# Gates of the delta rule computed inside the delta stage's programs instead of in a stage of their own

## The chip, the cores and the metric

The kernel runs on one core of one Trainium2 chip. The metric is device time in microseconds (us) of one execution; lower is better. The engines are named as in the profile: PE (matrix products; PEld is its weight load), DVE (vector), ACT (scalar functions), POOL (general purpose) and SP, which here only starts transfers.

## What is computed

Two transformer blocks in float32 on a batch of 2 sequences of 512 tokens, 256 wide: a gated delta rule and a small mixture of experts, then attention and a larger mixture of experts. The change touches only the first layer, the delta rule, which has 16 key heads and 32 value heads of 128. Cut to what matters:

```python
mixed = silu(causal_conv1d(x @ w_qkv, conv_w))      # 4 taps
q, k, v = split(mixed); q, k = l2norm(q), l2norm(k)
beta = sigmoid(x @ w_b)                             # one number per token and value head
g = -exp(A_log) * softplus(x @ w_a + dt_bias)       # one number per token and value head
for t in tokens:                                    # state S, 128x128 per value head
    S = S * exp(g[t]); delta = (v[t] - k[t] @ S) * beta[t]
    S = S + outer(k[t], delta); core[t] = q[t] @ S
out = rmsnorm(core) * norm_weight * silu(x @ w_z) @ w_out
```

The numbers `g` and `beta` are the gates. They are needed for all heads and are made once, from the normalised input.

## The kernel before, in words

`build` runs stages one after the other. Each stage is a block with one program per engine; between two blocks every engine waits for all the others. The first stage, `phase_norm`, loads the input, normalises it and turns it (`xnT`). The second, `phase_gates`, makes the gates of all heads. The third, `phase_delta`, does the delta rule, head after head; experts and attention follow.

`phase_gates` is one chain. PE multiplies `xnT` with the two gate weights (L242). DVE computes softplus by a polynomial and the sigmoid in single steps, each of which waits for the one before it (L289 to L323; ACT gives the exponentials at L261 to L265), and splits `g` into a high and a low part, `hi` and `lo`. PE sums these over the tokens of a chunk of 128 (L248 to L256). ACT copies one of the sums for a transfer to DRAM (L267, `gt_rows`) and exponentiates the others (L269 to L275). All per-head numbers end in one tile, `sc`.

`phase_delta` has its order of work written out by hand. `ORDER` is a list of step names. One pass over the list is a window; the number of plus signs behind a name is the number of windows by which that step lags, so that one window holds steps of up to four heads. Each engine runs the steps that it has a function for, in the order of the list. The steps of the first head that matter here:

- SP loads the head's weights `dr_wh` (L571), waits until POOL has cleared eleven buffers (L644 to L655), and then loads the gate rows `dr_rows` (L603).
- PE makes four products of `xnT` with `dr_wh` (steps `conv1`, `conv0`, `conv3`, `conv2`, L1122), each into one of four banks `dr_pp`.
- ACT takes the first tap of a product (`conv_r`, L763), DVE adds three more (`tapa`, `tapb`, `tapc`, L903), and ACT applies silu (L776). PE then turns the result (`queries`, L1130; `keys`, L1137).
- DVE copies the head's part of `sc` to `dr_hs` (`scal`, L896). POOL subtracts it from the gate rows (`gap`, L698 and L700, one per chunk), and ACT exponentiates that (`dexp`, L818).

Of the kernel before, what the change touches and what calls it, by code (L numbers as in the profile page):

```python
# [21 lines left out]
P = 128  # L22
# [22 lines left out]
NKIND = 7  # L45
# [156 lines left out]
def phase_gates(k, sc, sc_rows):  # L202


    nc = k.nc
    N = NT * HV
    with ExitStack() as ctx:
# [7 lines left out]
        ea = sb("ea", [P, HV])
        a, absa, e, den, s, s2, poly, sp_, g = (sb(n, [P, NT, HV]) for n in
                                                ("a", "absa", "e", "den", "s", "s2", "poly", "sp", "g"))
        bcl, eb, eb1, sg = (sb(n, [P, NT, HV]) for n in ("bcl", "eb", "eb1", "sg"))
        gs, up, hi, lo, emlo = (sb(n, [P, HK, CH * U]) for n in ("gs", "up", "hi", "lo", "emlo"))
        ps_ab = ctx.enter_context(nc.psum_tensor("gt_ps_ab", [P, NT, 2 * HV], F32))  # L220
        ps_cum = [ctx.enter_context(nc.psum_tensor(f"gt_ps_cum{i}", [P, 512], F32)) for i in range(5)]
        proj, chain, split, cum, rows, exps, ea_ready, e_ready, absd, bneg, eb_ready = (
            sem(n) for n in ("proj", "chain", "split", "cum", "rows", "exps", "ea_ready",
                             "e_ready", "absd", "bneg", "eb_ready"))
# [2116 lines left out]
```

## Time and profile before

| | |
|---|---|
| median of 3 runs | 1501.79 us (1500.82 to 1502.82) |
| the profiled execution | 1502.76 us, of which 1501.0 us are its span |
| PE busy | 1394.7 us, 93% of the span |
| DVE, ACT, POOL busy | 73%, 53%, 50% |
| mean granted clock of PE | 0.98 of full speed |

Busy time is the union of an engine's instructions in the profiled execution. A start time counts from the first instruction of the span. In rows of the timeline, the bracket at the end of a row is the time that the engine had been idle, and what ended that.

### The profile page before, as it was taken

Reading aid. Unit: us, or ns where it says so; the run is one execution under the profiler, and the core shown is the slowest. Engines: PE = TensorE matmul, PEld = TensorE weight load, DVE = VectorE, ACT = ScalarE, POOL = GpSimd, SP = SyncE. Lnnn points to the kernel's source line nnn. Section 1 sums busy time; section 2 is a strip of 40 time slices with the busy share of each in tenths; the row PEclk is TensorE's granted clock in tenths of the full one; section 3 lists DMA queues with packets and bytes.
Section 4 is the critical chain, followed back from the end, with each engine's and each line's share of the span. In section 5 each row is a group of like instructions: output and inputs, shape, how many; then the busy total and the mean of one; then the engine's idle time right before and its main releaser. Section 6 shows DMA issues by size and latency. Waiting matters only on the chain. (4 is left out here: it accounts for less than half of the span.)

```text
span 1501.0 us, 30933 instructions
## 1 busy us (share of the span) xinstructions
PE 1394.7 (93%) x10224; PEld 1024.7 (68%) x10224; DVE 1092.6 (73%) x2693; ACT 795.3 (53%) x2335; POOL 751.6 (50%) x1035
## 2 busy tenths in 40 slices
PE   3679999999999999999999999998799889988996
PEld 2347787787877777778777787777655455556674
DVE  4579789897898978989789898896454556744445
ACT  0647757677586775867758677574311035521121
POOL 0536666756667567575675756754500022324132
PEclk9999999999999999999999999999999999997999
DMA  1220211202122021221221212201011092001413
GB/s 42 82 69 23 56 33 49 73 23 56 34 53 68 22 57 40 45 70 22 56 45 48 62 23 56 41 23 21 1 67 42 11 343 67 2 1 53 138 53 116
DMA packets 128652, 82.14 MB, mean 55 GB/s; under 512 B 92304, under 2 KB 110992, under 8 KB 128496
## 3 DMA queue, kind: packets, MB, share of 16 engines
q1 hardware_dynamic: 125152, 72.93, 17.9%
q0 software_dynamic: 2256, 6.18, 1.2%
q8 instruction: 85, 1.39, 0.4%
q10 hardware_dynamic: 1088, 1.05, 0.2%
q14 instruction: 71, 0.58, 0.1%
HBM read 62.38 MB, written 17.74 MB: 53 GB/s over the span
## 5 line engine op out<-in xcount | busy, mean ns | idle before, releaser
L903 DVE SCALAR_TENSOR_TENSOR dr_acc<-dr_pp,dr_wh,dr_acc 128x509 f32<-128x509 f32 (+2 forms) x384 | 277.7, 744 | 67.9 <-ACT dr_acc L763 61.9
L1122 PE MATMUL dr_pp<-xnT,dr_wh 128*128 128x512 f32 x512 | 240.5, 603 | 12.1 <-DMA dr_wh<-in_w_head 5.4
L718 POOL TENSOR_TENSOR dr_ds<-dr_dl,dr_hs 128x512 f32<-128x512 f32 x48 | 50.6, 1054 | 226.9 <-ACT dr_dl L866 226.9
L1122 PEld LDWEIGHTS dr_pp<-xnT,dr_wh 128*128 128x128 f32 x512 | 93.4, 192 | 95.5 <-issue 75.7
L763 ACT ACTIVATE dr_acc<-dr_pp,dr_wh 128x512 f32<-128x512 f32 x128 | 86.4, 691 | 104.8 <-PE dr_pp L1122 99.1
L1277 PE MATMUL dr_pp<-dr_wo,xn 128*128 128x256 f32 x512 | 123.0, 384 | 4.1 <-issue 4.1
L1154 PE MATMUL dr_pp<-dr_wh,xnT 128*128 128x256 f32 x512 | 119.0, 381 | 0.0
L1277 PEld LDWEIGHTS dr_pp<-dr_wo,xn 128*128 128x128 f32 x512 | 94.5, 192 | 21.7 <-issue 11.4
L1154 PEld LDWEIGHTS dr_pp<-dr_wh,xnT 128*128 128x128 f32 x512 | 95.5, 191 | 12.8 <-issue 1.0
L730 POOL TENSOR_TENSOR xn<-xn,dr_zs 128x512 f32<-128x512 f32 x64 | 81.6, 1274 | 43.9 <-DVE xn L1097 43.9
L874 ACT ACTIVATE xn<-xn 128x128 f32<-128x128 f32 x256 | 75.9, 305 | 39.7 <-DVE xn L1097 37.5
L925 DVE TENSOR_TENSOR dr_vtok<-dr_pp,dr_vsc 128x512 f32<-128x512 f32 x64 | 43.9, 685 | 64.4 <-PE dr_pp L1144 64.4
L700 POOL TENSOR_TENSOR dr_dT<-dr_dT,cst 128x512 f32<-128x512 f32 x64 | 81.5, 1273 | 5.0
L698 POOL TENSOR_TENSOR dr_dT<-dr_rows,dr_hs 128x512 f32<-128x512 f32 x64 | 66.5, 1040 | 33.0 <-DVE dr_hs L896 23.5
L706 POOL TENSOR_TENSOR dr_dT<-dr_dT,cst 128x512 f32<-128x512 f32 x64 | 80.6, 1270 | 0.0
L750 POOL TENSOR_TENSOR xn<-xn,dr_fac 128x512 f32<-128x512 f32 x64 | 76.1, 1189 | 7.1
L179 POOL TENSOR_TENSOR rstd<-ln_in,mhalf 128x8 f32<-128x8 f32 x4 | 6.6, 1646 | 143.1 <-DVE ln_in L162 143.1
L1982 POOL TENSOR_SCALAR_AFFINE_SELECT at_pT<-at_pT 128x128 f32<-128x128 f32 x128 | 35.1, 292 | 81.9 <-ACT at_pT L2140 80.2
L2187 DVE CUSTOM_DVE_ANT_0 at_u<-at_u,at_mask 128x512 f32<-128x512 f32 (+3 forms) x128 | 58.5, 525 | 22.0 <-PE at_u L2034 21.0
L866 ACT ACTIVATE dr_dl<-dr_pA 128x512 f32<-128x512 f32 x64 | 38.7, 604 | 66.7 <-PE dr_pA L1239 66.5
L1690 ACT ACTIVATE so_sil<-so_gup 128x176 f32<-128x176 f32 x47 | 14.9, 317 | 103.6 <-PE so_gup L1613 103.6
L1250 PEld LDWEIGHTS dr_pB<-dr_dl,dr_dT 128*128 128x128 f32 x512 | 67.2, 191 | 3.3
(291 smaller groups left out, 3606.1 us busy)
## 6 DMA issues: line engine op xcount, KB each, us to landing
dr_rows<-gt_rows SPq DMA_DIRECT2D x64, 256.0 KB, 3.8
dr_wh<-in_w_head SPq DMA_DIRECT2D x16, 776.0 KB, 5.9
ex_w<-in_moe SPq DMA_DIRECT2D x18, 608.0 KB, 13.0
dr_wo<-in_w_out SPq DMA_DIRECT2D x16, 256.0 KB, 2.8
dr_sorted_x<-ex_zero SPq DMA_DIRECT2D x1, 3999.0 KB, 30.0
so_xt<-dr_sorted_x SPq DMA_DIRECT2D x3, 1032.0 KB, 10.6
m_w<-in_moe SPq DMA_DIRECT2D x8, 384.0 KB, 3.1
dr_blocks_l<-dr_nl SPq DMA_DIRECT2D x128, 16.0 KB, 1.7
```

Source lines behind the costliest of these rows:

```text
L698: pool.tensor_tensor(d, rows[p][:], over(hs[s][:, GRID, units(c)], 2, P), ALU.subtract).then_inc(s_gap, 1)
L700: pool.tensor_tensor(d, d, over(k.c(C_SIGN), 1, U), ALU.mult).then_inc(s_gap, 1)
L706: pool.tensor_tensor(d, d, over(k.c(C_LE), 1, U), ALU.mult).then_inc(s_am, 1)
L730: pool.tensor_tensor(core[:].rearrange("p (b v) d -> p b v d", b=B), o[:].rearrange("p (b v) d -> p b v d", b=B), z, ALU.mult).then_inc(s_ ...
L750: pool.tensor_tensor(core[:], core[:], over(fac[:], 2, DH), ALU.mult).then_inc(s_core, 1)
L763: act.activation(acc[q][:], flat(ps), ACT.Identity, scale=wh[at.ps][:, tap:tap + 1]).then_inc(s_first[q], 1)
L874: act.activation(osq[:, u], o[:, u], ACT.Square, accum_out=ss[:, u:u + 1]).then_inc(s_ss, 1)
L903: ins = dve.scalar_tensor_tensor(acc[q][:, back:], flat(ps)[:, 0:S - back], wh[at.ps][:, col:col + 1], acc[q][:, back:], ALU.mult, ALU.add)
L1122: mm = pe.matmul(flat(ps), wh[at.ps][:, w0:w0 + P], k.xnT[:, kt, b * S:(b + 1) * S], start=(kt == 0), stop=(kt == KT - 1))
L1154: mm = pe.matmul(ps[:, 2 * a:2 * a + 2].rearrange("p a b -> p (a b)"), k.xnT[:, kt, n * P:(n + 1) * P], wh[at.ps][:, w0:w0 + REP * DH], st ...
L1250: mm = pe.matmul(pB[:, u], dT[at.s][:, c, u], dl[:, u], start=True, stop=True)
L1277: mm = pe.matmul(ps[:, 2 * b:2 * b + 2].rearrange("p a b -> p (a b)"), cT[:, REP * b + w], wo[s][:, w], start=(w == 0), stop=(w == REP - 1))
```

## The change

`phase_gates` is gone. A class `Gates` holds its semaphores and buffers, and the same instructions stand in the programs of `phase_delta`. The products with the gate weights, the exponentials of the inputs and the DVE chain stand at the head of the programs. Three new names in `ORDER`, used in one window alone, place the rest: `gcum` (the sums over tokens, PE), `gexp` (the copy and the exponentials, ACT) and `scalf` (the last two steps of the gates and the copy to `dr_hs` for the first head, DVE). Most values of the gates lie in the two buffers `dr_zs`, which the stage itself writes later, and the products and sums in banks `dr_pI`, `dr_pA` and `dr_pB`. SP starts the first head's weights before the norm weight, and the transfer of the gate rows stands behind the weights and the wait for the cleared buffers.

```diff
-def phase_gates(k, sc, sc_rows):
...
+class Gates:
...
+        n = NT * HV
+        room = [t[:].rearrange("p n v d -> p (n v d)")[:, n * i:n * (i + 1)] for t in lent for i in range(8)]
+        (self.a, self.absa, self.e, self.den, self.s, self.s2, self.poly, self.sp, self.g, self.bcl, self.eb) = (
+            t.rearrange("p (n h) -> p n h", n=NT) for t in room[0:11])
+        self.gs, self.up, self.hi, self.lo, self.emlo = (t.rearrange("p (h q) -> p h q", h=HK) for t in room[11:16])
+        self.eb1, self.sg = (sb(n, [P, NT, HV]) for n in ("eb1", "sg"))
+        self.rows_sb = sb("rows_sb", [P, 2, P])
+        flat = [t[:].rearrange("p a b -> p (a b)") for t in banks]
+        self.ps_ab = flat[0].rearrange("p (n h) -> p n h", n=NT)
+        self.ps_rows = flat[1][:, 0:n]
+        self.ps_sums = [None, flat[2][:, 0:n], flat[3][:, 0:n], flat[0][:, 0:n], flat[1][:, 0:n]]
...
 ORDER = """
-tapa1+ conv0+ conv_r0+ tapb1+ am2++ conv3+ core_r3+++ tapc1+ conv2+ scaty++ tapa0+ silu1+ project3+++ tapb0+ gap2+
+tapa1+ conv0+ conv_r0+ gexp+ tapb1+ am2++ conv3+ core_r3+++ tapc1+ scalf+ conv2+ gcum+ scaty++ tapa0+ silu1+ project3+++ tapb0+ gap2+
...
+ONCE = ("gcum", "gexp", "scalf")
...
-    return [(w - LAG[name], name) for name in WINDOW if 0 <= w - LAG[name] < HK]
+    return [(w - LAG[name], name) for name in WINDOW if 0 <= w - LAG[name] < (1 if stem(name) in ONCE else HK)]
...
+        sc = sb("sc", [P, HK, NKIND, CH * U])
+        gt = Gates(k, ctx, (pI[0], pI[1], pA, pB), zs)
...
+            load_w(w_head_dram[0:1], 0)
             sp.dma_start(nw[:], norm_w_dram.rearrange("(p a) -> p a", a=1)).then_inc(s_nw, 16)
-            load_w(w_head_dram[0:1], 0)
             load_w(w_head_dram[1:2], 1)
             load_wo(w_out_dram[0:1], 0)
             sp.wait_ge(s_zero, N_ZERO)
+            sp.wait_ge(gt.rows, 1)
+            sp.dma_start(k.rows_dram.rearrange("(a h) c (u j) -> (h c u) a j", a=2, u=U), gt.rows_sb[:]
+                         ).then_inc(k.s_rows, 16)
...
+            def gexp(at):
+
+                act.wait_ge(gt.cum, 1)
+                act.activation(gt.rows_sb[:].rearrange("p a j -> p (a j)"), gt.ps_rows, ACT.Copy).then_inc(gt.rows, 1)
+                act.wait_ge(gt.cum, 2)
+                act.activation(sc[:, :, EGC, :], gt.sums(1), ACT.Exp).then_inc(gt.exps, 1)
+                act.wait_ge(gt.cum, 3)
+                act.activation(gt.emlo[:], gt.sums(2), ACT.Exp, scale=-1.0).then_inc(gt.exps, 1)
+                act.activation(sc[:, :, ELO, :], gt.sums(2), ACT.Exp).then_inc(gt.exps, 1)
+                for i, kind in ((3, ESFX), (4, ETOT)):
+                    act.wait_ge(gt.cum, i + 1)
+                    act.activation(sc[:, :, kind, :], gt.sums(i), ACT.Exp).then_inc(gt.exps, 1)
+
+            act.wait_ge(k.s_gates, 48)
+            act.activation(gt.ea[:], k.alog[:], ACT.Exp).then_inc(gt.ea_ready, 1)
+            act.wait_ge(gt.absd, 1)
+            act.activation(gt.e[:], gt.absa[:], ACT.Exp, scale=-1.0).then_inc(gt.e_ready, 1)
+            act.wait_ge(gt.bneg, 1)
+            act.activation(gt.eb[:], gt.bcl[:], ACT.Exp, scale=-1.0).then_inc(gt.eb_ready, 1)
...
+            dve.wait_ge(gt.proj, 1)
+            link(dve.tensor_tensor(gt.a[:], gt.ps_ab[:, :, HV:], over(k.dtb[:], 1, NT), ALU.add))
...
+            spread(sc[:, :, BETA, :], gt.sg).then_inc(gt.spread, 1)
+
+            def scalf(at):
+
+                dve.wait_ge(gt.exps, 1)
+                dve.tensor_copy(sc[:, :, GRID, :], gt.sums(1)).then_inc(gt.spread, 1)
+                dve.wait_ge(gt.exps, 2)
+                dve.wait_ge(gt.spread, 1)
+                dve.tensor_tensor(sc[:, :, BETAV, :], sc[:, :, BETA, :], gt.emlo[:], ALU.mult).then_inc(gt.spread, 1)
+                dve.wait_ge(gt.exps, 5)
+                dve.wait_ge(gt.spread, 3)
+                dve.tensor_copy(hs[at.ps][:], sc[:, at.PH]).then_inc(s_hs, 1)
+
             def scal(at):

                 s, h = at.ps, at.PH
+                if h == 0:
+                    return
...
+            def gcum(at):
+
+                pe.wait_ge(gt.split, 1)
+                for a in range(2):
+                    mm = pe.matmul(gt.ps_rows[:, a * P:(a + 1) * P], gt.hi[:, a * HK // 2:(a + 1) * HK // 2], k.c(C_LE),
+                                   start=True, stop=True)
+                mm.then_inc(gt.cum, 1)
+                pe.matmul(gt.sums(1), k.c(C_LE), gt.hi[:], start=True, stop=True).then_inc(gt.cum, 1)
+                pe.wait_ge(gt.split, 2)
+                pe.matmul(gt.sums(2), k.c(C_LE), gt.lo[:], start=True, stop=True).then_inc(gt.cum, 1)
+                for i, m in ((3, C_GT), (4, C_ONES)):
+                    if i == 4:
+                        pe.wait_ge(gt.rows, 1)
+                    pe.matmul(gt.sums(i), k.c(m), gt.hi[:], start=True, stop=False)
+                    pe.matmul(gt.sums(i), k.c(C_ONES), gt.lo[:], start=False, stop=True).then_inc(gt.cum, 1)
+
+            pe.wait_ge(k.s_gates, 48)
+            for n in range(NT):
+                for kt in range(KT):
+                    mm = pe.matmul(gt.ps_ab[:, n, :], k.xnT[:, kt, n * P:(n + 1) * P], k.w_ab[:, kt, :],
+                                   start=(kt == 0), stop=(kt == KT - 1))
+            mm.then_inc(gt.proj, 1)
...
-        with nc.sbuf_tensor("sc", [P, HK, NKIND, CH * U], F32) as sc, \
-                nc.sbuf_tensor("sc_rows", [P, 2, P], F32) as sc_rows:
-            with nc.sbuf_tensor("w_ab", [P, KT, 2 * HV], F32) as k.w_ab, nc.sbuf_tensor("dtb", [P, HV], F32) as k.dtb, \
-                    nc.sbuf_tensor("alog", [P, HV], F32) as k.alog:
-                phase_norm(k, "n0", tuple(d[n] for n in ("in_x", "in_cst", "in_w_ab", "in_dt_bias", "in_a_log",
-                                                         "in_router0", "in_router_bias")))
-                phase_gates(k, sc, sc_rows)
-            phase_delta(k, sc, d["in_w_head"], d["in_w_out"], d["in_norm_w"])
+        with nc.sbuf_tensor("w_ab", [P, KT, 2 * HV], F32) as k.w_ab, nc.sbuf_tensor("dtb", [P, HV], F32) as k.dtb, \
+                nc.sbuf_tensor("alog", [P, HV], F32) as k.alog:
+            phase_norm(k, "n0", tuple(d[n] for n in ("in_x", "in_cst", "in_w_ab", "in_dt_bias", "in_a_log",
+                                                     "in_router0", "in_router_bias")))
+            phase_delta(k, d["in_w_head"], d["in_w_out"], d["in_norm_w"])```

On PE, at the start of the stage, before (`gt_ps_ab` takes the products with the gate weights, `gt_ps_cum` the sums, `dr_pp` the first head's products):

```order
L242 MATMUL gt_ps_ab<-w_ab,xnT 128x64 x16
L248 MATMUL gt_ps_cum0<-cst,gt_hi 128x128 x2
L251 MATMUL gt_ps_cum1<-gt_hi,cst 128x256
L253 MATMUL gt_ps_cum2<-gt_lo,cst 128x256
L255 MATMUL gt_ps_cum3<-gt_hi,cst 128x256
L256 MATMUL gt_ps_cum3<-gt_lo,cst 128x256
```

and of the change, on the same engine at the same place (the sums now read `dr_zs1`):

```order
L1287 MATMUL dr_pI0<-w_ab,xnT 128x64 x16
L1109 MATMUL dr_pp0<-xnT,dr_wh0 128x512 x2
L1109 MATMUL dr_pp1<-xnT,dr_wh0 128x512 x2
L1109 MATMUL dr_pp2<-xnT,dr_wh0 128x512 x2
L1109 MATMUL dr_pp3<-xnT,dr_wh0 128x512 x2
L1272 MATMUL dr_pI1<-cst,dr_zs1 128x128 x2
L1275 MATMUL dr_pA<-dr_zs1,cst 128x256
L1277 MATMUL dr_pB<-dr_zs1,cst 128x256
```

The eight products of the first head have moved from behind the gates' sums to a place between the gate products and the sums.

On DVE, from the end of the gate chain on, before (the three L903 rows are the three taps of one product):

```order
L323 RECIPROCAL gt_sg<-gt_eb1 128x256
L312 COPY sc<-gt_sg 128x16x4x2 x2
L326 COPY sc<-gt_ps_cum1 128x16x16
L329 TENSOR_TENSOR sc<-sc,gt_emlo 128x16x16
L207 UNCONDITIONAL_BRANCH
L887 UNCONDITIONAL_BRANCH
L896 COPY dr_hs0<-sc 128x112
L903 SCALAR_TENSOR_TENSOR dr_acc1<-dr_pp0,dr_wh0,dr_acc1 128x511
L903 SCALAR_TENSOR_TENSOR dr_acc1<-dr_pp0,dr_wh0,dr_acc1 128x510
L903 SCALAR_TENSOR_TENSOR dr_acc1<-dr_pp0,dr_wh0,dr_acc1 128x509
```

and of the change:

```order
L860 RECIPROCAL gt_sg<-gt_eb1 128x256
L849 COPY dr_sc<-gt_sg 128x16x4x2 x2
L890 SCALAR_TENSOR_TENSOR dr_acc1<-dr_pp0,dr_wh0,dr_acc1 128x511
L890 SCALAR_TENSOR_TENSOR dr_acc1<-dr_pp0,dr_wh0,dr_acc1 128x510
L890 SCALAR_TENSOR_TENSOR dr_acc1<-dr_pp0,dr_wh0,dr_acc1 128x509
L866 COPY dr_sc<-dr_pA 128x16x16
L869 TENSOR_TENSOR dr_sc<-dr_sc,dr_zs1 128x16x16
L872 COPY dr_hs0<-dr_sc 128x112
L890 SCALAR_TENSOR_TENSOR dr_acc0<-dr_pp1,dr_wh0,dr_acc0 128x511
```

The end of a block (the two branches) is gone from between the gates and the taps, and the first three taps have moved ahead of the last three steps of the gates.

On ACT, the exponentials of the gates and the first work of the stage, before:

```order
L265 ACTIVATE gt_eb<-gt_bcl 128x256
L267 ACTIVATE sc_rows<-gt_ps_cum 128x256
L269 ACTIVATE sc<-gt_ps_cum 128x16x16
L271 ACTIVATE gt_emlo<-gt_ps_cum 128x256
L272 ACTIVATE sc<-gt_ps_cum 128x16x16
L275 ACTIVATE sc<-gt_ps_cum 128x16x16 x2
L207 UNCONDITIONAL_BRANCH
L755 UNCONDITIONAL_BRANCH
L763 ACTIVATE dr_acc<-dr_pp,dr_wh 128x512 x2
L776 ACT_TABLE_LOAD
L776 ACTIVATE dr_kq<-dr_acc 128x512
```

and of the change:

```order
L810 ACTIVATE dr_zs<-dr_zs 128x256
L671 ACTIVATE dr_acc<-dr_pp,dr_wh 128x512 x2
L795 ACTIVATE gt_rows_sb<-dr_pI 128x256
L797 ACTIVATE dr_sc<-dr_pA 128x16x16
L799 ACTIVATE dr_zs<-dr_pB 128x256
L800 ACTIVATE dr_sc<-dr_pB 128x16x16
L803 ACTIVATE dr_sc<-dr_pI 128x16x16 x2
L684 ACT_TABLE_LOAD
L684 ACTIVATE dr_kq<-dr_acc 128x512
```

The first taps of the first two products have moved ahead of the gates' copy and exponentials.

## Rows read from the trace of the kernel before

**Rows 1.** page, parts 1 and 2: busy time; the granted clock in 40 slices

```profile
PE 1394.7 (93%) x10224; PEld 1024.7 (68%) x10224; DVE 1092.6 (73%) x2693; ACT 795.3 (53%) x2335; POOL 751.6 (50%) x1035
...
PEclk9999999999999999999999999999999999997999
```

**Rows 2.** timeline of the gates: start us, us, engine, line, what, count, idle

```profile
18.90 7.06 PE L242 MATMUL gt_ps_ab<-w_ab,xnT 128*128 128x64 f32 x32 [0.94 <-PEq L132]
...
25.99 0.42 DVE L289 TENSOR_TENSOR gt_a<-gt_ps_ab,dtb 128x256 f32<-128x256 f32 x1 [8.16 <-PE gt_ps_ab L242]
...
36.85 1.22 PE L248 MATMUL gt_ps_cum<-cst,gt_hi 128*128 128x128 f32 x4 [10.90 <-DVE gt_hi L318]
...
38.11 0.38 ACT L267 ACTIVATE sc_rows<-gt_ps_cum 128x256 f32<-128x256 f32 x1 [10.45 <-PE gt_ps_cum L248]
...
39.28 0.36 DVE L312 COPY sc<-gt_sg 128x128 f32<-128x128 f32 x2
...
39.56 0.42 DVE L326 COPY sc<-gt_ps_cum 128x256 f32<-128x256 f32 x1
...
40.23 0.43 DVE L329 TENSOR_TENSOR sc<-sc,gt_emlo 128x256 f32<-128x256 f32 x1 [0.26 <-ACT gt_emlo L271]
...
41.85 0.38 ACT L275 ACTIVATE sc<-gt_ps_cum 128x256 f32<-128x256 f32 x1 [0.48 <-PE gt_ps_cum L256]
```

**Rows 3.** timeline of the delta stage's start, same columns

```profile
42.51 0.12 POOL L644 MEMSET dr_c_rqa<- 128x16 f32 x1 [29.69 <-POOLq L207]
...
42.54 1.98 DVE L896 COPY dr_hs<-sc 128x112 f32<-128x112 f32 x1 [1.88 <-PEq L207]
...
42.64 1.81 POOL L647 MEMSET dr_X<- 128x2048 f32 x1
...
42.87 0.90 SPq L571 DMA_DIRECT2D dr_wh<-in_w_head  x2
...
47.25 8.74 PE L1122 MATMUL dr_pp<-xnT,dr_wh 128*128 128x512 f32 x16 [5.43 <-DMA dr_wh<-in_w_head]
...
47.58 0.12 POOL L655 MEMSET dr_T<- 128x16 f32 x1
...
47.73 7.72 SPq L603 DMA_DIRECT2D dr_rows<-gt_rows  x4
...
51.66 8.88 DVE L903 SCALAR_TENSOR_TENSOR dr_acc<-dr_pp,dr_wh,dr_acc 128x511 f32<-128x511 f32 x12 [7.14 <-ACT dr_acc L763]
...
51.67 1.04 POOL L698 TENSOR_TENSOR dr_dT<-dr_rows,dr_hs 128x512 f32<-128x512 f32 x1 [3.96 <-DMA dr_rows<-gt_rows]
...
54.02 1.04 POOL L698 TENSOR_TENSOR dr_dT<-dr_rows,dr_hs 128x512 f32<-128x512 f32 x1
```

**Rows 4.** timeline of ACT in the first head, same columns

```profile
56.24 0.63 ACT L776 ACTIVATE dr_kq<-dr_acc 128x512 f32<-128x512 f32 x1 [0.15 <-DVE dr_acc L903]
...
58.98 0.63 ACT L818 ACTIVATE dr_dT<-dr_dT 128x512 f32<-128x512 f32 x1
...
60.51 0.64 ACT L818 ACTIVATE dr_dT<-dr_dT 128x512 f32<-128x512 f32 x1
```

**Rows 5.** line L896: count, shortest, median and longest ns, first and last start

```profile
L896 DVE COPY dr_hs<-sc x16: 206/208/1978, 42.5 to 968.9; 128x112 f32<-128x112 f32 x16
```

**Rows 6.** transfers from 0 to 90 us: issues, KB, median us to landing

```profile
gt_rows<-sc_rows SPq DMA_DIRECT2D x1, 128.0 KB, 1.8
```

**Rows 7.** by stretch: us, busy PE, PEld, DVE, ACT, POOL, clock, DMA share, GB/s

```profile
49.00:50.00 1.00, 1.00 (x3) 0.36 (x2) 0.00 (x0) 0.00 (x0) 0.00 (x0) 0.50 0.73 260
```

**Rows 8.** timeline of PE later in the first head

```profile
63.24 0.63 PE L1137 MATMUL dr_pp<-cst,dr_kq 128*128 128x128 f32 x4 [3.88 <-ACT dr_kq L776]
...
64.56 1.09 PE L1137 MATMUL dr_pp<-cst,dr_kq 128*128 128x128 f32 x4 [0.69 <-ACT dr_kq L776]
...
73.51 1.98 PE L1122 MATMUL dr_pp<-xnT,dr_wh 128*128 128x512 f32 x4 [1.24 <-DVE dr_acc L903]
...
79.63 3.78 PE L1122 MATMUL dr_pp<-xnT,dr_wh 128*128 128x512 f32 x4 [4.14 <-DVE dr_dT L946]
```

More of the change, by code:

```diff
@@ L888, in _, with link @@
         def _(dve):
+            done = [0]
+            def link(ins):
+                done[0] += 1
+                ins.then_inc(gt.chain, 1)
+                dve.wait_ge(gt.chain, done[0])
+            dve.wait_ge(gt.proj, 1)
+            link(dve.tensor_tensor(gt.a[:], gt.ps_ab[:, :, HV:], over(k.dtb[:], 1, NT), ALU.add))
+            dve.scalar_tensor_tensor(gt.absa[:], gt.a[:], -1.0, gt.a[:], ALU.mult, ALU.max).then_inc(gt.absd, 1)
+            dve.tensor_scalar(gt.bcl[:], gt.ps_ab[:, :, 0:HV], -80.0, None, ALU.max).then_inc(gt.bneg, 1)
@@ new lines, in _ @@
+            dve.wait_ge(gt.e_ready, 1)
+            link(dve.tensor_scalar(gt.den[:], gt.e[:], 2.0, None, ALU.add))
+            link(dve.reciprocal(gt.s[:], gt.den[:]))
+            link(dve.tensor_tensor(gt.s[:], gt.s[:], gt.e[:], ALU.mult))
+            link(dve.tensor_tensor(gt.s2[:], gt.s[:], gt.s[:], ALU.mult))
+            terms = 9
+            link(dve.tensor_scalar(gt.poly[:], gt.s2[:], 2.0 / (2 * terms + 1), None, ALU.mult))
+            for n in range(terms - 1, 0, -1):
+                link(dve.scalar_tensor_tensor(gt.poly[:], gt.poly[:], 2.0 / (2 * n + 1), gt.s2[:], ALU.add, ALU.mult))
@@ new lines, in _, with spread @@
+            link(dve.scalar_tensor_tensor(gt.poly[:], gt.poly[:], 2.0, gt.s[:], ALU.add, ALU.mult))
+            link(dve.scalar_tensor_tensor(gt.sp[:], gt.a[:], 0.0, gt.poly[:], ALU.max, ALU.add))
+            dve.wait_ge(gt.ea_ready, 1)
+            link(dve.scalar_tensor_tensor(gt.g[:], gt.sp[:], -1.0, over(gt.ea[:], 1, NT), ALU.mult, ALU.mult))
+            def spread(to, src):
+                for b in range(B):
+                    dst = to.rearrange("p h (c b v) -> p b h c v", c=CH, b=B)[:, b]
+                    ins = dve.tensor_copy(dst, src[:, b * CH:(b + 1) * CH, :].rearrange(
+                        "p c (h v) -> p h c v", v=REP))
+                return ins
@@ L1279, in project @@
                 mm.then_inc(s_full, 1)
-            run(pe, {"conv": conv, "queries": queries, "keys": keys, "vals": vals, "gate": gate,
+            def gcum(at):
[18 more added lines that the diff above has]
+            mm.then_inc(gt.proj, 1)
+            run(pe, {"gcum": gcum, "conv": conv, "queries": queries, "keys": keys, "vals": vals, "gate": gate,
                      "gram": gram, "v": v, "y": y, "recall": recall, "recallq": recallq,
```

132 lines of the change are left out of this document (22 added, 110 removed).

## The prediction, made before the change was run

> **What bounds the kernel now.** I read the page first. PE is busy for 93% of the span and its granted clock is full in nearly every slice [rows 1], so over the whole kernel PE decides. That is an average, and the change lies in the first 60 us, so I read the timeline from 0 to 60 us next. The gates are one chain there [rows 2]. PE makes the gate products from 18.90 to 25.96. DVE then works without a gap from 25.99 until 39.64, where the copies of `beta` end (39.28 + 0.36). PE joins at 36.85 for the sums, after 10.90 us of waiting, and ACT ends the stage at 42.23 (41.85 + 0.38). Only then does the delta stage begin, on all engines at about 42.5 [rows 3]: the clears on POOL (idle for 29.69 us before them), the start of the weight transfers, and the first product at 47.25, for which PE waited 5.43 us on the weights. The first tap on DVE starts at 51.66. So from the last gate step on DVE (40.23 + 0.43 = 40.66) to the first tap, DVE has 11.0 us in which it does one copy. What bounds this stretch is order: two groups of work that do not need each other, one behind the other. Behind the taps, ACT is the engine to watch [rows 4]: its silu at 56.24 waited 0.15 us for a tap, and its exponentials of the first two chunks run at 58.98 and 60.51.
>
> **What moves, and what it costs.** No product, exponential or DVE step of the gates is removed. One block end is. I lay the same durations out again from 18.9 us, the start of the gates' stage, which is now the start of the delta stage.
>
> *PE.* The gate products keep their place and end at 25.96. The weights are asked for at once. Before, they were asked for from 42.87 on and the first product ran at 47.25 [rows 3], 4.4 us later; so they are there by about 23.3, ahead of the end of the gate products. The four head products (16 passes, 8.74 us) then end at 25.96 + 8.74 = 34.7. The sums need `hi`, which is ready at 36.85 as before, so PE is 2.1 us early and the sums are where they were.
>
> *ACT.* The first two `conv_r` follow the products, near 30 us, and are done long before the sums. The copy for the gate rows stays at 38.11 and the last exponential ends at 42.23.
>
> *DVE.* The chain ends at 39.64 as before. Now come three taps of 0.74 us (12 took 8.88), to 41.9; then the three last steps of the gates, 0.42 and 0.43 [rows 2] and the copy to `dr_hs`, and the fourth tap. The first two of these steps end at 42.8, so the wait for the last exponential (42.23) costs nothing.
>
> The copy to `dr_hs` is a choice. It took 1.98 us in the first head, and 0.21 us is the median of all sixteen [rows 5]. The long one began at 42.54 and ended at 44.52, just behind the first large clear on POOL, 42.64 to 44.45 [rows 3]. The Trainium skill, "SBUF — State Buffer", section "Who interferes with whom", says that DVE and GpSimd share one pair of ports as an exclusive lock, that plain copies and `tensor_scalar` can need it, and that the one that comes second stands still until the first is through. The trace agrees, with 1.98 against 0.21 us. That rule speaks against a change that puts the gate chain into the programs that also clear buffers, for the chain has such steps. By the rows the clears last from 42.51 to 47.70, 5.2 us [rows 3]; started at 18.9 they end at 24.1, 1.9 us before the chain begins. So I take 0.21 us, as POOL then stands waiting; 1.98 us is the other end, and would take 1.8 us off the gain.
>
> With 0.21 and about 0.1 for hand-overs, `dr_hs` is ready at 43.1 and the fourth tap starts there. Before, it started at 51.66 + 3 x 0.74 = 53.88. **The fourth tap, and what hangs on it, is 10.8 us earlier.** (The first three taps are 12.0 us earlier; the 1.1 us of gate steps between are given back.)
>
> *Does the rest follow?* The silu of the first product has its taps at 41.9 and its ACT at 42.23 plus a table load; the silu at 56.24 waits for the sixth tap, so it comes at 45.4. The two exponentials would come at 48.2 and 49.7. They need POOL's `gap` steps, and POOL moves less. The gate rows are copied at 38.49; the transfer to DRAM lands 1.8 us after its start [rows 6], and the loads behind it took 3.9 us until POOL could start (47.73 to 51.67 [rows 3]). With issue time that is 44.5 for the first `gap`, 7.2 us earlier than before. A chunk takes 2.35 us (51.67 to 54.02), so two chunks are done at 46.9 and 49.2, in time for 48.2 and 49.7, the second by 0.5 us. This is the tightest place. Each further us by which the rows land late takes up to one off.
>
> *Clock.* After the products PE idles, and its clock can fall or rise at other places than before. At 49 to 50 us the granted clock was 0.50, that is 1.2 GHz [rows 7], 2 us after a wait of 5.43 us; the later slow groups also follow waits [rows 8]: four turns took 1.09 us instead of 0.63, and the two products at 79.63 took 3.78 us where those at 73.51 took 1.98. If both slow groups ran at full clock, 0.46 + 1.80 = 2.3 us more could be gained; if their fast twins turned slow, as much could be lost. I take none, and keep both ends. Code and transfers behind the first head are as before, and the first product of the second head starts from events that all shift, so I carry the 10.8 us to the end.
>
> **The sum.** 1502.76 - 10.8 = 1492.0 us for the profiled execution. That one stood 0.97 us above the median of its runs, so the median should be 1501.79 - 10.8 = **1491.0 us**; with the clock's two ends 1488.7 to 1493.3. A measurement of this kernel tells about 0.2%, 3 us, from no change.
>
> **Rivals.**
>
> - *Slow products ahead of the sums.* PE's queue now has the head products ahead of the sums. If all 16 passes ran at the rate of the slow four (3.78 us), they took 15.1 us and ended at 41.1; the sums, the exponentials and `dr_hs` would be 4.2 us late. `dr_hs` then waits for ACT until 46.4, the fourth tap starts at 46.7, and the gain is 7.2 us: 1494.6. For it: the stage's products begin slow in the trace. Against: they reached full speed within 8.74 us from an idle start, and here PE comes from 7 us of work.
> - *The clears lie over the chain.* If POOL came 1.9 us or more late, the chain's copies and `tensor_scalar` steps would stand behind the clears, by up to 5.2 us: gain 5.6, 1496.2. Against: POOL has nothing else to do, and began with the block at 42.51.
> - *The time is taken back.* The shift would have to meet a wait that does not move. I find none in the first head: its transfers are started by its own steps. If there is one (a row load that keeps its time, say), the time stays within 1499 to 1504.
> - *Slower: the weights come late.* PE reaches the products ahead of the sums, so all gates stand behind the transfer of the first head's weights. If that lands at 28.1 or later, the products end after 36.85 and every further us delays the sums, `dr_hs` and the taps. The gain is gone at about 39 us, 20 us after the start of the transfer, and behind that the kernel is slower: landing at 43 would give 1506. For it: two weight loads and `dr_wo` share the queue. Against: it took 4.4 us with the same company.
>
> **Chances.** The forecast with either turn of the clock 0.83, slow products 0.05, clears 0.03, taken back 0.06, slower 0.03. The likeliest case alone spans 1488.7 to 1493.3. The range also takes in the slow products and a little of a better clock: 1487.5 to 1495.5, which leaves out about 2 in 10. Faster 0.91, same 0.06, slower 0.03.
>
> **What the next profile would show.** Right: head products start on PE at about 26 and end before 36.9; DVE's gate chain has no gaps from 26.0 to 39.6; the clears on POOL end near 24; the copy to `dr_hs` takes 0.2 us and ends near 43.1; the fourth tap starts there; `gap` starts near 44.5; ACT's second chunk exponential comes near 49.7 without a wait for POOL; and the first product of the second head is about 11 us earlier. Wrong: a DVE gate step of over 1 us that took 0.3, sums that wait for PE's own products, exponentials that wait for `gap`, or a shift that is 11 us in the first head and smaller at its end.

## The result, and the profile after

| | median, us | runs |
|---|---|---|
| before | 1501.69 | 4, 1500.82 to 1502.82 |
| changed | 1486.13 | 4, 1484.95 to 1488.81 |

The ratio is 0.9898 (95% interval 0.9881 to 0.9916). The gain is 15.6 us, where 10.8 were forecast, and the median lies 1.4 us under the range of 1487.5 to 1495.5. The profiled execution took 1485.15 us with a span of 1483.4 us.

The page of the changed kernel, parts 1 and 2, answers to [rows 1]:

```profile
PE 1388.1 (94%) x10224; PEld 1016.8 (69%) x10224; DVE 1090.7 (74%) x2693; ACT 796.1 (54%) x2335; POOL 751.9 (51%) x1035
...
PEclk9899999999999999999999999999999999998998
```

The counts are the same, so no work was removed. But PE was busy for 6.6 us less. Equal instructions in less busy time mean a faster pace, and that is the first sign that not all of the gain comes from the order of the work.

The timeline of the changed kernel (start us, us, engine, line, what, count, idle) answers to [rows 2 to 4, 8]:

```profile
19.02 4.81 PE L1287 MATMUL dr_pI<-w_ab,xnT 128*128 128x64 f32 x32 [0.94 <-PEq L132]
...
23.62 9.43 PE L1109 MATMUL dr_pp<-xnT,dr_wh 128*128 128x512 f32 x16
23.86 0.42 DVE L826 TENSOR_TENSOR dr_zs<-dr_pI,dtb 128x256 f32<-128x256 f32 x1 [5.91 <-PE dr_pI L1287]
24.00 0.12 POOL L563 MEMSET dr_T<- 128x16 f32 x1
...
34.73 0.71 PE L1272 MATMUL dr_pI<-cst,dr_zs 128*128 128x128 f32 x4 [1.68 <-DVE dr_zs L855]
...
37.16 0.36 DVE L849 COPY dr_sc<-gt_sg 128x128 f32<-128x128 f32 x2
...
37.44 2.31 DVE L890 SCALAR_TENSOR_TENSOR dr_acc<-dr_pp,dr_wh,dr_acc 128x511 f32<-128x511 f32 x3
...
38.07 0.38 ACT L803 ACTIVATE dr_sc<-dr_pI 128x256 f32<-128x256 f32 x1 [0.48 <-PE dr_pI L1282]
...
40.51 0.22 DVE L872 COPY dr_hs<-dr_sc 128x112 f32<-128x112 f32 x1
...
40.65 6.65 DVE L890 SCALAR_TENSOR_TENSOR dr_acc<-dr_pp,dr_wh,dr_acc 128x511 f32<-128x511 f32 x9
41.07 1.04 POOL L606 TENSOR_TENSOR dr_dT<-dr_rows,dr_hs 128x512 f32<-128x512 f32 x1 [16.94 <-DMA dr_rows<-gt_rows]
...
47.27 0.64 ACT L726 ACTIVATE dr_dT<-dr_dT 128x512 f32<-128x512 f32 x1
...
65.86 3.67 PE L1109 MATMUL dr_pp<-xnT,dr_wh 128*128 128x512 f32 x4 [4.01 <-DVE dr_dT L933]
```

The order is the one that was forecast. The head products (L1109) run beside DVE's gate chain and end at 33.05, before the sums (L1272) at 34.73. The clears end at 24.12, 0.26 us behind the first step of the gate chain (23.86), which took the same 0.42 us as before. The copy to `dr_hs` takes 0.22 us, not the 1.98 of [rows 5], and the fourth tap follows at 40.65. The second exponential, at 47.27, waited for nobody. One row is not as forecast: the gate products took 4.81 us and not 7.06 as in [rows 2], and ended at 23.83.

So the stretch is best measured from the end of the gate products to the fourth tap. Before, that is 25.96 to 53.88, 27.92 us. Here it is 23.83 to 40.65, 16.82 us. The difference is 11.1 us. The other 6.5 us of the 17.6 by which the spans differ (1501.0 - 1483.4) lie elsewhere.

### The profile page after: what moved, and what is told of

It is laid out like the page before. It is cut to its first block and busy times, and to the rows that moved or that the text cites. A ratio compares the mean times of both kernels' runs of the same rounds, so it can differ in the third digit from the quotient of the medians.

```text
span 1483.4 us, 30922 instructions
## 1 busy us (share of the span) xinstructions
PE 1388.1 (94%) x10224; PEld 1016.8 (69%) x10224; DVE 1090.7 (74%) x2693; ACT 796.1 (54%) x2335; POOL 751.9 (51%) x1035
## 5 line engine op out<-in xcount | busy, mean ns | idle before, releaser
L890 DVE SCALAR_TENSOR_TENSOR dr_acc<-dr_pp,dr_wh,dr_acc 128x509 f32<-128x509 f32 (+2 forms) x384 | 277.9, 744 | 59.9 <-ACT dr_acc L671 53.9
L1109 PE MATMUL dr_pp<-xnT,dr_wh 128*128 128x512 f32 x512 | 243.6, 610 | 4.6 <-DVE dr_dT L933 4.0
L1109 PEld LDWEIGHTS dr_pp<-xnT,dr_wh 128*128 128x128 f32 x512 | 94.7, 195 | 88.9 <-issue 77.2
L671 ACT ACTIVATE dr_acc<-dr_pp,dr_wh 128x512 f32<-128x512 f32 x128 | 86.5, 692 | 98.3 <-PE dr_pp L1109 92.5
L1141 PE MATMUL dr_pp<-dr_wh,xnT 128*128 128x256 f32 x512 | 119.5, 382 | 0.0
L1141 PEld LDWEIGHTS dr_pp<-dr_wh,xnT 128*128 128x128 f32 x512 | 96.0, 192 | 12.9 <-issue 1.0
L606 POOL TENSOR_TENSOR dr_dT<-dr_rows,dr_hs 128x512 f32<-128x512 f32 x64 | 66.7, 1043 | 45.0 <-DVE dr_hs L883 24.9
L179 POOL TENSOR_TENSOR rstd<-ln_in,mhalf 128x8 f32<-128x8 f32 x4 | 6.6, 1646 | 140.8 <-DVE ln_in L162 140.8
```

Of the source, the lines that this page charges most:

```text
L606: pool.tensor_tensor(d, rows[p][:], over(hs[s][:, GRID, units(c)], 2, P), ALU.subtract).then_inc(s_gap, 1)
L671: act.activation(acc[q][:], flat(ps), ACT.Identity, scale=wh[at.ps][:, tap:tap + 1]).then_inc(s_first[q], 1)
L890: ins = dve.scalar_tensor_tensor(acc[q][:, back:], flat(ps)[:, 0:S - back], wh[at.ps][:, col:col + 1], acc[q][:, back:], ALU.mult, ALU.add)
L1109: mm = pe.matmul(flat(ps), wh[at.ps][:, w0:w0 + P], k.xnT[:, kt, b * S:(b + 1) * S], start=(kt == 0), stop=(kt == KT - 1))
L1141: mm = pe.matmul(ps[:, 2 * a:2 * a + 2].rearrange("p a b -> p (a b)"), k.xnT[:, kt, n * P:(n + 1) * P], wh[at.ps][:, w0:w0 + REP * DH], st ...
```

## The experiments

No experiment leaves out a part of the computation. Some add products of constants, which write to a bank that is overwritten later. "The changed kernel's 16 runs" are those of the result and of its four repeats; their mean is 1487.55 us, from 1484.31 to 1491.48. The 58 runs of the kernel before that were timed beside these experiments have a mean of 1500.76, from 1493.9 to 1506.57. The difference of the two means is 13.2 us, with a 95% interval of 11.7 to 14.7; with the two single runs of the kernel before below, it is 13.1. So some 2 of the first 15.6 us were the luck of four runs on each side. A figure with ± behind it is such a difference of means with its 95% interval.

### The same two kernels again

No edit; only new executions.

> The kernel before again, unchanged, for a second profile. Theory clock: the gate products take anything between 4 and 7.1 us, and the stages behind the delta rule differ by some us from the first profile where the granted clock falls at other places. Rival: 7.06 us again, within 0.1 us.

> The changed kernel again, unchanged. In its first profile the gate products on PE took 4.81 us where they took 7.06 us before, and the first head ran 13.5 us earlier where 10.8 us were forecast. Theory clock: the gate products ran partly at full clock by chance, so their time differs from execution to execution, between about 4 and 7.1 us, and the shift of the first head with it, between 10.8 and 13.5 us; the times spread over some 4 us, median 1485 to 1490 us. Rival: something in the changed kernel makes the gate products faster (another bank, another place); they take 4.8 us in every profile, and the first head is 13.5 us earlier each time.

> The kernel before unchanged, for a third profile. Two profiles so far spent about 41 us at half the granted clock after 1040 us, three profiles of the changed kernel 41, 37 and 27 us, and the one with 41 us (same gate products of 7.06 us too) was 11.3 us shorter than the kernel before, as the forecast says. Theory clock: the rest of the measured 14 us is stretches of half clock that the changed kernel often and the kernel before seldom escapes; this profile shows about 41 us again and a span near 1500 to 1501 us. Rival: the stretches are spread as widely in the kernel before, and it shows 27 to 35 us with a span of 1494 to 1498 us.

> The changed kernel unchanged, for a third profile. Theory clock: from the end of the gate products to the fourth tap it takes 16.8 us again, within 0.2 (28.0 and 28.4 in the two profiles of before); what differs from the other two profiles lies in stretches where the granted clock falls elsewhere, and the span is 1483 to 1489 us. Rival: the 16.8 us differ too, by over 1 us.

> The changed kernel unchanged, for a fourth profile. Theory clock: from the end of the gate products to the fourth tap 16.8 us; the span follows the gate products (4.6 to 7.1 us) and the time at half clock after 1030 us, within 1 us of 1489.7 less what both are shorter than 7.06 and 41 us (half of the second counted). Rival: the span does not follow these two.

> The changed kernel unchanged, for more times and a fifth profile. So far ten times average 1487.9 us, 47 of the kernel before about 1501 us, 13 us apart, where profiles of equal time at half clock behind 1020 us lie 10.1 to 11.3 us apart. Theory chance: the late half clock falls on either kernel alike and the gap shrinks towards 11 us as times are added, median 1488 to 1490.5 us. Theory place: the changed kernel reaches the late stages at another distance from the last change of the clock, escapes half clock there more often, and the gap stays 13 to 14 us, median 1486 to 1488 us.

`after_again` gave 1488.25 us (ratio 0.9905, 0.989 to 0.9921), `after_more` 1486.89 (0.9911, 0.9888 to 0.9935). One run each: `after_third` 1491.48, `after_fourth` 1489.59, `before_again` 1501.54, `before_third` 1496.25. The gate products took 4.61 us in `before_again` and 7.06 in `before_third`. Of the four repeats of the changed kernel, in the order of the list, they took 5.11, 7.06, 7.06 and 4.65. So their pace is no property of either kernel. The median of `after_more` lies where its expectation put it if the late clock depends on when the late stages are reached (1486 to 1488), and under what it gave for chance (1488 to 1490.5). For `before_third` the rival of its expectation came true (span 1494.5 us).

That allows a comparison like for like. `after_third` is a trace of the changed kernel with gate products of 7.06 us, as in the trace of before. Its timeline:

```profile
18.78 7.06 PE L1287 MATMUL dr_pI<-w_ab,xnT 128*128 128x64 f32 x32 [0.94 <-PEq L132]
...
25.63 8.85 PE L1109 MATMUL dr_pp<-xnT,dr_wh 128*128 128x512 f32 x16
...
42.52 0.22 DVE L872 COPY dr_hs<-dr_sc 128x112 f32<-128x112 f32 x1
42.66 6.65 DVE L890 SCALAR_TENSOR_TENSOR dr_acc<-dr_pp,dr_wh,dr_acc 128x511 f32<-128x511 f32 x9
43.40 1.04 POOL L606 TENSOR_TENSOR dr_dT<-dr_rows,dr_hs 128x512 f32<-128x512 f32 x1 [19.53 <-DMA dr_rows<-gt_rows]
...
86.60 7.13 PE L1109 MATMUL dr_pp<-xnT,dr_wh 128*128 128x512 f32 x16 [1.31 <-ACT dr_zs L721]
...
1332.45 1.64 POOL L179 TENSOR_TENSOR rstd<-ln_in,mhalf 128x8 f32<-128x8 f32 x1 [17.62 <-DVE ln_in L162]
...
1357.35 1.21 POOL L1594 DMA_INDIRECT dr_sorted_x<-ex_rows,so_pos  x1 [23.26 <-DVE so_pos L1786]
```

The last three rows are marks far behind the change: the second head's first products, the last normalisation, and the first gather for the large mixture of experts. The same marks in the kernel before:

```profile
97.75 7.13 PE L1122 MATMUL dr_pp<-xnT,dr_wh 128*128 128x512 f32 x16 [1.29 <-ACT dr_zs L813]
...
1343.54 1.64 POOL L179 TENSOR_TENSOR rstd<-ln_in,mhalf 128x8 f32<-128x8 f32 x1 [17.62 <-DVE ln_in L162]
...
1368.44 1.21 POOL L1584 DMA_INDIRECT dr_sorted_x<-ex_rows,so_pos  x1 [23.27 <-DVE so_pos L1776]
```

And in the first trace of the changed kernel:

```profile
84.36 7.03 PE L1109 MATMUL dr_pp<-xnT,dr_wh 128*128 128x512 f32 x16
...
1326.98 1.64 POOL L179 TENSOR_TENSOR rstd<-ln_in,mhalf 128x8 f32<-128x8 f32 x1 [15.91 <-DVE ln_in L162]
...
1350.23 1.21 POOL L1594 DMA_INDIRECT dr_sorted_x<-ex_rows,so_pos  x1 [21.61 <-DVE so_pos L1786]
```

| mark | before to `after_third` | before to the first trace after |
|---|---|---|
| second head | 11.15 | 13.39 |
| last normalisation | 11.09 | 16.56 |
| first gather | 11.09 | 18.21 |
| end of the span | 11.3 | 17.6 |

In the middle column the shift is made in the first head and stays. In the right one 2.24 us more are there at the second head. Of these, 2.01 are there at the fourth tap (42.66 - 40.65): the gate products were 2.25 us shorter (7.06 - 4.81) and began 0.24 us later. Another 4.2 come by the end, nearly all behind 1010 us (the shift is 13.56 there), where the two kernels do the same.

Equal gate products are not enough for like for like. `after_fourth` has 7.06 us too, and the same 23.88 us from their start to the fourth tap (42.92 - 19.04) as `after_third` (42.66 - 18.78). But the end of its first head is longer:

```profile
79.81 7.76 PE L1141 MATMUL dr_pp<-dr_wh,xnT 128*128 128x256 f32 x24
...
88.28 7.03 PE L1109 MATMUL dr_pp<-xnT,dr_wh 128*128 128x512 f32 x16
```

These 24 products took 5.34 us in `after_third` and 5.35 in each of the three traces of the kernel before. The granted clock was 0.50 here from 80 to 84 us, and 1.00 in `after_third` from 78 to 86. From the fourth tap to the second head it is 45.36 us instead of 43.94, 1.4 more. With a start 0.26 us later (19.04 against 18.78), the shift against before at the second head is 9.47 us (97.75 - 88.28) and not 11.15. In the other three traces of the changed kernel they took 6.55, 7.68 and 6.42 us. The expectation of `after_fourth` missed: from the gate products and some 31 us at half clock in the late stages it asked for a span near 1484.6 us, and the span was 1487.8; these 1.7 us are about half of the miss. That of `after_third` held for the stretch (16.82 us) and missed the span by 0.7 us.

The rows by stretch show the granted clock in the late stages (us, busy PE, clock, DMA share, GB/s). The kernel before:

```profile
1320.00:1400.00 80.00, 70.11 (x324) 0.87 0.19 63
```

The same kernel in `before_third`:

```profile
1320.00:1400.00 80.00, 67.75 (x327) 0.94 0.24 79
```

The changed kernel in `after_third`, the stretch 10 us earlier:

```profile
1310.00:1390.00 80.00, 70.11 (x323) 0.87 0.21 68
```

Its first trace, 14 us earlier:

```profile
1306.00:1386.00 80.00, 70.01 (x339) 0.91 0.24 78
```

Before and `after_third` have the same 0.87 there and lie 11.1 us apart. `before_third` is the same program as before and had more of this stretch at full clock. Its gather came at 1362.62 instead of 1368.44 and its span was 1494.5 us instead of 1501.0, though its first head was as slow (gate products 7.06, first tap at 51.77). So an unchanged kernel moves by 6.5 us, and by the traces it is the clock in the late stages that differs.

### Products of constants ahead of the gate products

In both kernels, PE's part of `phase_norm` gets:

```diff
+            if load:
+                pe.wait_ge(loaded, 32)
+                idle_products(k, pe, ps[3][:].rearrange("p a b -> p (a b)"), 4)
```

> The kernel before with the same four products of a constant. Theory clock: the gate products take 3.5 to 4.8 us instead of 7.06, the sums run at half or full clock as before, and the time falls by 2 to 4 us to about 1498 to 1500 us. Rival: the gate products stay at 7.06 us and the time at 1501.7 us.

> The changed kernel with four products of a constant (512 columns each, thrown away) on PE ahead of the first turn, where PE has nothing to do (7.6 to 14.3 us). Theory clock: PE comes to the turn and the gate products at full clock, the gate products take 3.5 to 4.8 us in every execution, and the median is 1483 to 1486 us, 0 to 3 us below the changed kernel. Rival: the gate products do not depend on the clock; no change of the time, or up to 1 us more where the four products end late.

`before_warm`: 1499.16 us, ratio 0.9983 (0.9966 to 1.0), gate products 4.65 us. `after_warm`: 1484.3 us, 0.9887 (0.9872 to 0.9902). Against the means of the kernels without the edit these are -2.1 (±2.1, at the edge of the noise) and -3.3 us (±1.4). The timeline of `after_warm`:

```profile
17.60 3.75 PE L1290 MATMUL dr_pI<-w_ab,xnT 128*128 128x64 f32 x32 [0.94 <-PEq L132]
...
32.26 1.22 PE L1275 MATMUL dr_pI<-cst,dr_zs 128*128 128x128 f32 x4 [3.50 <-DVE dr_zs L858]
...
38.93 0.22 DVE L875 COPY dr_hs<-dr_sc 128x112 f32<-128x112 f32 x1 [0.99 <-ACT dr_sc L806]
```

The gate products can take 3.75 us, so 7.06 is nearly the half pace throughout. Their pace is a term of its own, worth up to 3.3 us here, and 2.45 (7.06 - 4.61) as far as the traces of the kernel before show. It can also be had by luck: in `delay3` below, whose first head is that of the changed kernel, they took 3.76 us. Part of the gain is lost again here. PE now ends its products early, waits 3.50 us, does the sums at the slow pace (1.22 us as in [rows 2], against 0.71), and `dr_hs` waits 0.99 us for ACT's exponentials. The wait alone doesn't settle the pace of the sums: in `delay3` they took 0.71 us behind a wait of 3.36.

### The old order inside the new stage

The three new steps move to where the old order would put them:

```diff
-tapa1+ conv0+ conv_r0+ gexp+ tapb1+ am2++ conv3+ core_r3+++ tapc1+ scalf+ conv2+ gcum+ scaty++ tapa0+ silu1+ project3+++ tapb0+ gap2+
+scalf+ tapa1+ conv0+ conv_r0+ tapb1+ am2++ conv3+ core_r3+++ tapc1+ conv2+ scaty++ tapa0+ silu1+ project3+++ tapb0+ gap2+
...
-conv1 gap1 vals_r2+ conv_r1 core3++ project_r2++
+gcum gexp conv1 gap1 vals_r2+ conv_r1 core3++ project_r2++
```

> The changed kernel with the gates and the first head's products in the old order: the sums stand ahead of the head products on PE, the copy and exponentials ahead of the first two conv_r on ACT, the last gate steps and the copy to dr_hs ahead of the first tap on DVE. The merged block, the early weights and the early clears stay. Theory order: with gate products that end near 24 us, PE leaves the sums at 38 to 40 and starts the head products at once, where the second profile of the kernel before starts them at 45.5; the first tap comes near 43 to 45 (there 50.1), and of the 11 to 12 us half is left: 5 to 7 us below the kernel before, 1494 to 1496.5 us. Rival: merging the blocks and loading early is all of it, the order inside does not matter: 1486 to 1489 us, as the changed kernel.

1493.18 us, ratio 0.9945 (0.9926 to 0.9965), on average 5.2 us (±2.4) above the changed kernel, and a little under the 1494 to 1496.5 that were expected. Timeline:

```profile
41.95 7.03 PE L1109 MATMUL dr_pp<-xnT,dr_wh 128*128 128x512 f32 x16
...
44.65 8.88 DVE L890 SCALAR_TENSOR_TENSOR dr_acc<-dr_pp,dr_wh,dr_acc 128x511 f32<-128x511 f32 x12 [1.87 <-ACT dr_acc L671]
```

The head products wait behind the gates on PE, with their weights long there; in `after_third`, with the same gate products, they began at 25.63. The fourth tap comes at 44.65 + 3 x 0.74 = 46.9, against 42.66. So the merge alone (no block end, weights and clears early) is worth about 7 of the 11.1 us in the first head, and the order inside it 4, by one trace of each.

### Clears that start late, and weights that start last

```diff
+            pool.wait_ge(gt.proj, 1)
             pool.memset(c_rqa[:], 1.0 / DH).then_inc(s_zero, 1)
```

> The changed kernel with POOL's clears waiting for the end of the gate products, so that they lie over the first 5 us of the gate chain on DVE. Theory shared port (DVE and POOL lock each other out): the plain steps of the chain that fall into the clears stand still for up to 1.8 us each, the chain of 13.7 us becomes 15 to 17 us, and the fourth tap and the time are 1.5 to 3 us later, 1488.5 to 1490.5 us. Rival: no such lock, the long copy to dr_hs before had another cause: the chain stays at 13.7 us and the time at 1487 us.

```diff
-            load_w(w_head_dram[0:1], 0)
             sp.dma_start(nw[:], norm_w_dram.rearrange("(p a) -> p a", a=1)).then_inc(s_nw, 16)
             load_w(w_head_dram[1:2], 1)
             load_wo(w_out_dram[0:1], 0)
+            load_w(w_head_dram[0:1], 0)
```

> The changed kernel with the first head's weights asked for last, behind the second head's and the output weights. Theory slack: they land 3 to 4 us later, the head products start at 26 to 28 instead of 23.6 and end at 34 to 36.5, the sums wait at most 1.5 us for them; the time is that of the changed kernel within 1.5 us. Rival: the weights are on the path, and the time is 3 to 4 us longer, 1490 to 1491 us.

`clears_late`: 1489.24 us, ratio 0.9921 (0.9896 to 0.9947). Timeline:

```profile
26.27 1.81 POOL L556 MEMSET dr_X<- 128x2048 f32 x1
...
26.91 0.42 DVE L830 TENSOR_SCALAR dr_zs<-dr_pI 128x256 f32<-128x256 f32 x1
...
27.48 3.76 DVE L833 TENSOR_SCALAR dr_zs<-dr_zs 128x256 f32<-128x256 f32 x1
...
31.15 0.15 POOL L564 MEMSET dr_T<- 128x16 f32 x1
31.27 1.75 DVE L834 RECIPROCAL dr_zs<-dr_zs 128x256 f32<-128x256 f32 x1
```

One `tensor_scalar` of 0.29 us (as in `after_third`, at 27.24) took 3.76 and ended when the clears did. Here the rival "the clears lie over the chain" happens: the price is 3.5 us on DVE, under its bound of 5.2, but in one step and not as the 1.8 us for each step that were expected. The `tensor_scalar` ahead of it, which reads the bank `dr_pI`, took its 0.42 us during the first large clear. The fourth tap came at 47.21, 28.19 us after the start of the gate products, where `after_third` has 23.88 (42.66 - 18.78), so 4.3 us later. The mean time is 2.4 us (±3.0) above the changed kernel's, so the whole time alone doesn't show it, and the trace does. The Trainium skill, "SBUF — State Buffer", section "Who interferes with whom", says that the engine that comes second is blocked while the first holds the shared ports. The trace agrees with 3.76 against 0.29 us. It also shows that DVE didn't get in between two clears: it was held for the rest of their run, not for one of them.

`weights_last`: 1485.45 us, 0.9899 (0.9874 to 0.9923). The head products waited 0.84 us for the weights and ended at 37.00, the sums came at 37.12 and the fourth tap at 43.04. That is 23.88 us after the start of the gate products (19.16), as in `after_third`. So the place of the first load is worth nothing in the first head, and there were 0.1 us to spare; the rival of late weights would begin just behind this. Yet the mean of its six runs is 2.0 us (±1.5) under the changed kernel's, where its expectation allowed 1.5 us by the median, and nothing in the first head accounts for it. So two kernels with the same first head can differ by about what the products of constants gained in the kernel before (2.1). This run also serves as a second pair like for like: its granted clock in the late 80 us was 0.94, as in `before_third`. Between these two the shifts are 11.18 at the second head (98.13 to 86.95), 11.15 (1339.39 to 1328.24), 11.14 (1362.62 to 1351.48) and 10.6 at the end.

### More products of constants

`warm_sums` is `after_warm` with three more ahead of the sums, and `warm_all` has four more ahead of the last products of the first head:

```diff
             def gcum(at):

+                idle_products(k, pe, flat(pI[1]), 3)
                 pe.wait_ge(gt.split, 1)
...
+                if at.h == 0 and j == 7:
+                    idle_products(k, pe, flat(pI[1]), 4)
```

> The kernel with four products of a constant ahead of the first turn, and three more between the first head's products and the sums of the gates, where PE waited 3.5 us. In the kernel without these three the sums ran at half clock (1.22 us for the first), and the copy to dr_hs waited for the last exponential until 38.9, 1 us behind DVE's own steps. Theory clock: the sums run at full clock, the last exponential is 1.5 to 2 us earlier, dr_hs 0.9 us; median 1483 to 1484.3 us. Rival: the three products end behind the gates' hi part and delay the sums: 1484.5 to 1486 us.

> As warm_sums, with four more products of a constant ahead of the first head's last product (conv7), where PE waits 4 us for a bank. In the changed kernel conv7 ran at half clock there (3.67 instead of 1.98 us), and the first tap of ACT and DVE waited for it. Theory clock: conv7 runs at full clock, the rest of the first head is 1.7 us earlier and the median 1481.5 to 1483 us. Rival: what is gained there is lost where the clock falls later; the time of warm_sums within 0.7 us.

`warm_sums`: 1483.39 us, ratio 0.9893 (0.987 to 0.9917). Its timeline:

```profile
28.96 2.74 PE L125 MATMUL dr_pI<-cst 128*128 128x512 f32 x6
...
32.38 0.71 PE L1276 MATMUL dr_pI<-cst,dr_zs 128*128 128x128 f32 x4 [0.68 <-DVE dr_zs L858]
...
38.16 0.22 DVE L875 COPY dr_hs<-dr_sc 128x112 f32<-128x112 f32 x1
```

The sums are back at 0.71 us and the wait ahead of `dr_hs` is gone. The median is the lowest of all runs, and the mean is 3.4 us (±2.6) below the changed kernel's. That it beats `after_warm` (3.3 below) is not shown. `warm_all`: 1488.27 us, 0.9913 (0.989 to 0.9937). The four products took 1.98 us at 64.03 instead of 2.69 at 63.72, but the second head began at 83.32 instead of 82.63. Both theories missed: the mean is 3.4 us (±3.0) above that of `warm_sums`. Of that the trace shows 0.7 at the second head; the rest stays open.

### A delay in the middle

One, two or three products of constants hold PE up in the ninth head:

```diff
+                if at.h == 8 and j == 0:
+                    idle_products(k, pe, flat(ps), 1)
```

> The changed kernel with one product of a constant (512 columns, overwritten) on PE in the middle of the delta stage (ninth head), where PE has hardly any wait: all that follows is 0.86 us later. Theory place: the late stages meet the clock elsewhere, and the time at half clock behind 1020 us becomes another one, typically for all executions of this kernel; the median differs from the changed kernel by something other than +0.9 us, from -3 to +4 us. Theory chance: the median is that of after_more plus 0.9 us, within 0.8 us.

> As delay1 with two products: 1.71 us later. Theory place: the median differs from after_more by another amount than +1.7 us (-3 to +5 us). Theory chance: +1.7 us within 0.8 us.

> As delay1 with three products: 2.57 us later. Theory place: -3 to +5 us, not in line with delay1 and delay2; the kernel with the weights asked for last (median 1485.5 us, 1.6 us under the changed kernel though its first head was no earlier) would lie near this one. Theory chance: +2.6 us within 0.8 us.

1488.62 (ratio 0.9917, 0.9893 to 0.994), 1490.19 (0.9931, 0.9911 to 0.9952) and 1488.84 us (0.9928, 0.9905 to 0.9951). Against the median of `after_more`, as the expectations had it, they are 1.7, 3.3 and 2.0 us later, where chance allowed 0.9, 1.7 and 2.6, each within 0.8: the first two missed. Six runs of a kernel don't tell this. Against the changed kernel's 16 runs the means are 0.8 (±2.7), 2.6 (±1.4) and 2.0 us (±2.6) later, and the delays of 0.86, 1.71 and 2.57 us lie within each interval. So jumps of over about 3 us, as a late clock that depends on when the late stages are reached could give, are not there; smaller ones are not excluded.

## Why the prediction was wrong

By its own steps:

- **PE, "the gate products keep their place and end at 25.96".** Missed in the first trace (23.83), since their pace differs from run to run; in `after_third` 25.84. The head products ended at 33.05 and 34.48, forecast 34.7.
- **DVE, the chain and the taps.** Held. In `after_third`, which began 0.12 us earlier than before, the copies of `beta` ended at 39.53 (39.64 forecast) and the fourth tap came at 42.66 (43.1). The hand-overs were less than the tenths that were taken.
- **The copy to `dr_hs`, the choice of 0.21 us.** Held, 0.22; `clears_late` shows what the other end looks like.
- **"Does the rest follow?"** Held in `after_third`. The first `gap` came at 43.40 (44.5), the second exponential at 49.28 (49.7) without a wait, and the shift is 11.15 at the second head and 11.09 at 1357 us. In `after_fourth` 1.4 us of it went to the half clock at the end of the first head.
- **Clock, "I take none, and keep both ends".** This is the step that failed. Its ends counted two small groups in the first head, ±2.3 us. One of them did stay slow (3.67 us, [rows 8]). But the gate products themselves take anything from 4.61 to 7.06 us in the kernel before and from 3.76 to 7.06 in the changed one, other groups at the end of the first head run slow too (7.76 us instead of 5.34), and the late stages, where the granted clock differs (0.87 or 0.94), move an unchanged kernel by 6.5 us. The trace of before was slow in both (7.06 us; clock 0.87), and the first trace after was quicker in both (4.81 us; clock 0.91).
- **The sum.** The term for the change, 10.8 us, measured 11.1 like for like, and the profiled time of such a run, 1491.48 us, stands beside the forecast 1492.0. The number asked for was a median over runs that differ in the clock, and its range had 3.5 us for that on the low side, less than the spread of one kernel. That such a run comes so close to 1492.0 is in part the choice of the run: it was the slowest of the 16. By all 16 runs the median is 1487.8 us, 3.2 below the forecast.

The rivals: slow products ahead of the sums didn't happen (the head products took 8.85 us in `after_third`, 9.43 in the first trace and 9.93 in `weights_last`, and ended ahead of the sums each time); the clears held up no step of the chain, though with gate products of 3.76 us (`delay3`) they reached 1.3 us into it, and the `tensor_scalar` that `clears_late` held began 0.06 us behind the last of them; the shift met no wait that doesn't move; the weights were in time, or late by 0.24 to 0.51 us where the gate products took 3.75 or 3.76 us (`after_warm`, `warm_sums`, `warm_all`, `delay3`).

What stays open is about 2 us. The means differ by 13.2 (11.7 to 14.7), the traces like for like by 11.1. The marks speak for the clock as the rest, but whether the changed kernel runs into the half clock less often, or its 16 runs were lucky, is not settled. The end of the first head speaks against the former: there the changed kernel was slow in four of five traces, with 1.4 us lost in two of them, the kernel before in none of three. The Trainium skill, "TensorE: Matmul & The Clock Gate", section "Part 1: The HAM clock gate (the "warmup" mystery)", says that the number of slow products at a start differs between runs of the same kernel, and that no fixed count should be fitted. The traces agree in that, with 7.06, 4.61 and 7.06 us for the same 32 products of the kernel before.

## What to carry to other kernels

When two stages need nothing from each other, lay the products of the second beside the vector chain of the first; here the merged programs gave about 7 us and the order inside them 4. Before a gain of under 1% is forecast to the microsecond, take two or three traces of the unchanged kernel and see what moves by itself: its span ranged over 6.5 us in three traces, more than half of the change. To judge the change, compare traces that had the same clock, mark by mark.

## What the runs showed of the hardware

PE's granted clock can fall while the profile shows PE busy without a pause. By stretch (us, busy PE and number of products, clock, DMA share, GB/s), the gate products of the changed kernel:

```profile
20.00:21.00 1.00, 1.00 (x11) 1.00 0.47 118
21.00:22.00 1.00, 1.00 (x9) 0.75 1.08 447
22.00:23.00 1.00, 1.00 (x7) 0.50 0.79 261
```

The granted clock goes from 1.00 to 0.50, that is from 2.4 to 1.2 GHz, in the middle of 32 products of 64 columns, and the products per us from 11 to 7. Ahead of this PE had been idle for 0.94 us and busy since 19.02. The DMA share rises in the same us, but it is not what slows the products: in `delay3`, from 21 to 22 us, 11 ran beside a share of 0.89 and 366 GB/s, more than beside the 7 above.

```profile
21.00:22.00 1.00, 1.00 (x11) 1.00 0.89 366
```

The same products in the kernel before:

```profile
20.00:21.00 1.00, 1.00 (x6) 1.00 0.00 0
```

There the row says 1.00, but only 6 products ran, the pace of the 0.50 above. So a 1.00 at the start of a trace, ahead of any change of the clock in its rows, can't be trusted here; the number of products, or their duration against the shortest seen (3.75 us), tells the pace.
